# Second chunk's norms on GpSimd, the last chunk's projections one chunk later, and the third and fourth chunk's stacks turned by transposing DMAs

### Which function is being tuned?

```python
xn = layernorm(x)
q, k, v = xn @ Wq + bq, xn @ Wk + bk, xn @ Wv + bv
q_hat = q / (norm(q, axis=-1) + 1e-6)          # the same for k_hat
q_r, k_r = rope(q_hat * alpha * 4), rope(k_hat)
scores = where(causal, q_r @ k_r.T / 4, -inf)   # per head, 2048 x 2048
attn = softmax(scores)
y = (attn @ v) @ Wo + bo
ffn = rms_norm(silu(gate) * up) @ wq_p.T        # gate, up = xn @ wq_gu.T; wq_* ternary weights
out = x + y + ffn
```

### What was edited?

Three things. The sums of squares and the inverse square root of chunk 1's norms are computed by POOL ahead of its first mask; DVE takes over at the reciprocal. Projections 12 to 15, which stood between steps 11, 13, 15 and 17 of chunk 1, stand after steps 1, 3, 5 and 9 of chunk 2. The turns of chunks 2 and 3 leave the plan of PE and DVE; SP issues eight transposing DMAs for each of the two chunks instead, behind the y transfers of pass 1 of the chunk before, and PE waits for all of them at the chunk's start. With the turns gone, `normalise(c, 0)` has a place of its own in the plan, two steps before the chunk's end.

```diff
-T_LEFT = [10, 8, 6, 4, 2]
+N_LEFT = 2
+TDMA = 2 * BPC * 16
-Q_STEP = {11: 12, 13: 13, 15: 14, 17: 15}
+Q_STEP = {1: 12, 3: 13, 5: 14, 9: 15}
@@ attention_plan
-        if c == 1 and n - first[c] in Q_STEP:
+        if c == 2 and n - first[c] in Q_STEP:
             plan.append(("Q", Q_STEP[n - first[c]]))
         if 0 < c < NCH - 1:
-            left = first[c + 1] - 1 - n
-            if left in T_LEFT:
-                plan.append(("T", c + 1, UNITS[T_LEFT.index(left)]))
+            if first[c + 1] - 1 - n == N_LEFT:
+                plan.append(("N", c))
@@ sync
                     sp.dma_start(yden[half, i // 2, :], yraw[1:128:2, i % 2, :]).then_inc(y_in[i % 2], 16)
+                    if i == 1 and 0 < c < NCH - 1:
+                        for k in range(2):
+                            sp.wait_ge(stack_ready, 2 * (c + 1) + 2 - k)
+                            for n in range(BPC):
+                                cols = slice(CH * (c + 1) + BLK * n, CH * (c + 1) + BLK * (n + 1))
+                                if k == 0:
+                                    sp.dma_start_transpose(kst[:, :, cols], qs_rows[:, n, HEADS * ROWS:KSLOT * ROWS]).then_inc(turned_in, 16)
+                                else:
+                                    sp.dma_start_transpose(qst[:, (c + 1) % 2, :, BLK * n:BLK * (n + 1)],
+                                                           qs_rows[:, n, 0:HEADS * ROWS]).then_inc(turned_in, 16)
@@ gpsimd
             values(0)
+            def scale_1():
+                pool.wait_ge(squared, 2 * BPC)
+                for k in range(2):
+                    sq_k = squares_1[k][:, :, 0:QK].rearrange("p n (h d) -> p n h d", d=D)
+                    half = [t[:, 2 * QKH * k:2 * QKH * (k + 1)].rearrange("p (n h) -> p n h", n=2) for t in (psq, py)]
+                    add = nc.gpsimd.tensor_tensor
+                    for w, (src, dst) in ((8, (sq_k, sq_k)), (4, (sq_k, sq_k)), (2, (sq_k, sq_k))):
+                        link(add(dst[:, :, :, 0:w], src[:, :, :, 0:w], src[:, :, :, w:2 * w], ALU.add))
+                    link(add(half[0], sq_k[:, :, :, 0], sq_k[:, :, :, 1], ALU.add))
+                link(nc.gpsimd.tensor_scalar(py[:, :], psq[:, :], 1e-30, None, ALU.max))
+                root = proot[:, :]
+                link(nc.gpsimd.tensor_scalar(root.bitcast(i32), py[:, :].bitcast(i32), -0.5, float(0x5f3759df), ALU.mult, ALU.add))
+                link(nc.gpsimd.tensor_scalar(py[:, :], py[:, :], -0.5, None, ALU.mult))
+                for _ in range(3):
+                    link(nc.gpsimd.tensor_tensor(pa[:, :], root, root, ALU.mult))
+                    link(nc.gpsimd.tensor_tensor(pb_[:, :], pa[:, :], py[:, :], ALU.mult))
+                    link(nc.gpsimd.tensor_scalar(pa[:, :], pb_[:, :], 1.5, None, ALU.add))
+                    link(nc.gpsimd.tensor_tensor(root, pa[:, :], root, ALU.mult))
+                link(nc.gpsimd.tensor_tensor(pa[:, :], psq[:, :], root, ALU.mult))
+                nc.gpsimd.tensor_scalar(pscale[:, :], pa[:, :], 1e-6, None, ALU.add).then_inc(pscale_ready, 1)
+            scale_1()
             pool.wait_ge(xh_ready, PAIRS)
-                if kind == "c" and c == 1 and i == RATIO - 1:
+                if kind == "c" and c == 2 and i == 0:
                     values(NCH - 1)
@@ vector
-                elif c == 1:
-                    dve.wait_ge(squared, 2 * BPC)
-                    for k in range(2):
-                        ins = nc.vector.tensor_reduce(...)
-                    link(ins)
@@ rope_a
+                if c == 1:
+                    dve.wait_ge(pscale_ready, 1)
+                    link(nc.vector.reciprocal(n2[:, :], pscale[:, :]))
+                else:
                     ...
@@ rope_c
-                    dve.wait_ge(turned, NT * c)
+                    dve.wait_ge(turned, NT * min(c, 2))
+                    if c == NCH - 1:
+                        dve.wait_ge(turned_in, TDMA)
@@ vector, the plan
-                        normalise(c - 1, 0)
+                        normalise(0, 0)
                 elif e[0] == "S":
                     if e[1] == 0:
-                        squares(1)
                         rope_a(1)
                         rope_b(1)
+                elif e[0] == "N":
+                    normalise(e[1], 0)
@@ tensor, start of a chunk
                     if c < 2:
                         pe.wait_ge(turned_out_act, 2 * (c + 1))
+                    else:
+                        pe.wait_ge(turned_in, TDMA * (c - 1))
```

More of the change, by code:

```diff
@@ L175, in layer_kernel @@
         nvy = sb("nvy", [128, BPC * QKH], f32)
+        psq, pscale = sb("psq", [128, BPC * QKH], f32), sb("pscale", [128, BPC * QKH], f32)
+        pa, pb_, py, proot = [sb(f"pn{k}", [128, BPC * QKH], f32) for k in range(4)]
         rstd = sb("rstd", [128, NBLK], f32)
@@ L232, in layer_kernel @@
         turned_out = sem("turned_out")
+        turned_in = sem("turned_in")
         turned_out_act = sem("turned_out_act")
@@ L249, in layer_kernel @@
         big_ready = sem("big_ready")
+        pscale_ready = sem("pscale_ready")
         shift_ready = sem("shift_ready")
@@ L675, in squares @@
                     link(nc.vector.tensor_reduce(n2[:, 0:NH], flat(rb), AX.X, ALU.add))
-                elif c == 1:
-                    dve.wait_ge(squared, 2 * BPC)
-                    for k in range(2):
-                        ins = nc.vector.tensor_reduce(
-                            n2[:, 2 * QKH * k:2 * QKH * (k + 1)].rearrange("p (n h) -> p n h", n=2),
-                            squares_1[k][:, :, 0:QK].rearrange("p n (h d) -> p n h d", d=D), AX.X, ALU.add)
-                    link(ins)
                 else:
@@ L692, in rope_a @@
                 rows = qkv_v[:, BPC * c:BPC * (c + 1), 0:QK]
[L693 to L699, removed]
+                if c == 1:
+                    dve.wait_ge(pscale_ready, 1)
+                    link(nc.vector.reciprocal(n2[:, :], pscale[:, :]))
+                else:
+                    link(nc.vector.tensor_scalar(nvy[:, :], n2[:, :], 1e-30, None, ALU.max))
+                    root = rb[:, 0:NH]
+                    rsqrt(root, nvy[:, :], nva[:, :], nvb[:, :])
+                    link(nc.vector.tensor_tensor(nva[:, :], n2[:, :], root, ALU.mult))
+                    link(nc.vector.tensor_scalar(nvb[:, :], nva[:, :], 1e-6, None, ALU.add))
+                    link(nc.vector.reciprocal(n2[:, :], nvb[:, :]))
                 n2n = n2[:, :].rearrange("p (n h) -> p n h", n=BPC)
```

### What did one profiled run look like?

One profiled execution on the slowest core, in us unless ns is written; L12 is line 12 of the kernel. 1 busy time (PEld: TensorE's weight loads), 2 busy tenths in 40 slices (PEclk: granted clock), 3 DMA queues, 4 the chain that ended last, 5 costly groups with the idle time before them and its releaser, 6 DMA issues.

```text
span 432.4 us, 7579 instructions
## 1 busy us (share of the span) xinstructions
PE 385.5 (89%) x2916; PEld 155.1 (36%) x2916; DVE 283.5 (66%) x584; ACT 333.6 (77%) x422; POOL 139.1 (32%) x195
## 2 busy tenths in 40 slices
PE   4778868799998999998979989999999899999994
PEld 4455314124432142212222321211223466666664
DVE  4869895997526409997154399997412766666665
ACT  1277866796797979998979999999999555656560
POOL 5640375065045040303020050200202344545452
PEclk9889988699999999999999999999999999999998
DMA  6600002000100000111000002120000000101011
GB/s 164 171 0 2 3 27 74 3 0 2 49 26 4 27 2 0 50 51 43 7 9 21 24 26 73 50 73 2 26 2 0 26 0 2 49 2 51 0 49 50
DMA packets 15563, 13.37 MB, mean 31 GB/s; under 512 B 6048, under 2 KB 12960, under 8 KB 15520
## 3 DMA queue, kind: packets, MB, share of 16 engines
q1 hardware_dynamic: 14944, 12.59, 9.4%
q10 hardware_dynamic: 576, 0.21, 0.2%
HBM read 6.50 MB, written 2.10 MB: 20 GB/s over the span
## 4 chain that ended last, share of the span: by engine, by line
PE 40%; ACT 26%; DVE 18%; issue 12%; POOL 2%; DMA 1%; POOLq 0%; DVEq 0%; ACTq 0%
ACT probs L589 25%; PE pp L1181 12%; PE pp L1134 9%; PE pp L1113 5%; PE pp L1197 5%; PE pp L1069 3%; DVE yden L792 2%; PE pp L988 2%; POOL probs L487 2%; DVE rb L349 1%; DVE ra L354 1%; DMA x<-in_L_attn_x_dram 1%; DVE ra L359 1%; PE pp L1037 1%; DVE ra L704 1%
## 5 line engine op out<-in xcount | busy, mean ns | idle before, releaser
L589 ACT ACTIVATE probs<-pp 128x1024 f32<-128x1024 f32 x272 | 253.1, 1123 | 25.5 <-PE pp L1113 25.1
L1134 PE MATMUL pp<-probs,vst 128*32 128x512 f32 (+3 forms) x1280 | 150.1, 551 | 10.0 <-POOL probs L487 5.6
L487 POOL TENSOR_SCALAR_AFFINE_SELECT probs<-probs 128x256 f32<-128x256 f32 (+1 forms) x112 | 55.5, 514 | 232.9 <-ACT probs L589 230.2
L1113 PE MATMUL pp<-stacks 64*128 64x512 f16 (+3 forms) x640 | 97.9, 357 | 16.7 <-ACT probs L589 5.0
L1113 PEld LDWEIGHTS pp<-stacks 64*128 64x128 f16 x640 | 24.8, 94 | 133.4 <-ACT probs L589 102.4
L515 POOL TENSOR_TENSOR probs<-probs 128x512 f32<-128x512 f32 x28 | 42.7, 1526 | 35.7 <-ACT probs L610 35.5
L1181 PE MATMUL pp<-xh,qkv 128*128 128x512 f16 x128 | 48.5, 379 | 1.4 <-DVE probs L956 1.4
L1181 PE MATMUL pp<-xl,qkv 128*128 128x512 f16 x128 | 48.5, 379 | 0.0
L1134 PEld LDWEIGHTS pp<-probs,vst 128*32 128x32 f32 x1280 | 27.4, 109 | 58.7 <-issue 41.7
L601 ACT ACTIVATE probs<-pp 128x512 f32<-128x512 f32 x32 | 19.1, 597 | 30.7 <-PE pp L1181 30.5
L956 DVE TENSOR_TENSOR probs<-probs,pp 128x512 f32<-128x512 f32 x32 | 21.9, 685 | 20.3 <-ACT probs L601 17.4
(11 more groups left out here) (142 smaller groups left out, 387.7 us busy)
## 6 DMA issues: line engine op xcount, KB each, us to landing
x<-in_L_attn_x_dram SPq DMA_DIRECT2D x4, 512.0 KB, 5.6
w<-in_L_ffn_w_gate_up_dram SPq DMA_DIRECT2D x8, 256.0 KB, 2.9
ynum<-yraw SPq DMA_DIRECT2D x16, 128.0 KB, 2.7
yden<-yraw SPq DMA_DIRECT2D x16, 128.0 KB, 2.8
out_dram<-x SPq DMA_DIRECT2D x3, 512.0 KB, 2.9
w<-in_L_ffn_w_proj_dram SPq DMA_DIRECT2D x4, 256.0 KB, 2.9
out_dram<-x SPq DMA_DIRECT2D x4, 128.0 KB, 1.8
wqkv<-in_L_attn_Wq_dram SPq DMA_DIRECT2D x1, 256.0 KB, 6.3
```

Source lines behind the costliest of these rows:

```text
L487: nc.gpsimd.affine_select(out=d, in_=d, compare_op=ALU.is_ge, fill=0.0, base=0, pattern=[[0, d.shape[1]], [1, BLK]], channel_multiplier=-1 ...
L589: nc.scalar.activation(probs_v[:, n % PRING, 2 * p:2 * p + 2, :], pair(SLOT[("S", n, p)])[:, :, :], ACT.Exp, scale=exp_scale).then_inc(pro ...
L1113: ins = mm(pair(SLOT[u])[:, j, col:col + CH - q0], kst[rows, i, BLK * s:BLK * (s + 1)], qst[rows, c % 2, RATIO // 2 * i + p, q0:CH], start ...
L1134: ins = mm(acc(i)[32 * r:32 * r + 32, q0:CH], vst[:, s, i, :], probs_v[:, n % PRING, bank, col:col + CH - q0], start=s == 0, stop=n == LAS ...
```

### How fast was the old version?

| | |
|---|---|
| time, median of 3 runs | 436.39 us (433.05 to 437.4) |
| the profiled execution's own time | 434.27 us |
| its span | 432.4 us |
| mean granted TensorE clock | 0.973 |
| PE busy | 385.5 us, 89% |
| ACT busy | 333.6 us, 77% |
| DVE busy | 283.5 us, 66% |
| POOL busy | 139.1 us, 32% |
| chain that ended last | PE 40%, ACT 26%, DVE 18%, issue 12% |
| L515, POOL add of 128x512 f32 | mean 1526 ns |
| L503, POOL add of 128x1024 f32 | 2.36 us |
| L399, ynum<-yraw, 128 KB | 2.7 us from issue to landing |
| out_dram<-x, 512 KB | 2.9 us from issue to landing |

### What happened to the run time?

| | before | changed |
|---|---|---|
| time, median of 4 runs each | 434.92 us (433.05 to 437.4) | 439.07 us (438.24 to 440.73) |
| the profiled execution's own time | 434.27 us | 439.57 us |
| its span | 432.4 us | 437.8 us |
| mean granted TensorE clock | 0.973 | 0.965 |

The account below looks back on a forecast made before the run. DVE was taken to bound chunk 0 and chunk 1's first half, nearly full PE and ACT the rest; terms of -3, -7, +4 and -1 us sum to -7 us, giving 429 us, range 421 to 438.

Parts of the forecast that it names:

- Chunk 1, second half, -7 us: Second half of chunk 1: five turns and two projections with their bias leave PE, so 7 us less.
- Chunk 0, -3 us: Chunk 0 and chunk 1's DVE-bound half: norms on POOL free DVE of 3.3 us, PE follows, 3 us less.
- Chunk 2, +4 us: Chunk 2: the turns leave (-3.5 us), four projections come (+7.5 us), so 4 us more.
- The chunk starts, -1 us: Two chunk starts: the waits for the last turn's copy go, 1 us less.
- The way to a slower kernel that the prediction named: Chunk 2's start: transposing DMAs land some 30 us after issue, PE stands 15 us, 443 us; slower by over 1%: 0.16.

### Why was the prediction wrong?

The forecast was 429 us, 7 us less; measured were 439.07 us, 4.2 us more than the kernel before. Its terms, one by one.

**The main cause.** The projections 12 to 15, moved from chunk 1 to chunk 2, make the changed kernel slower: put back into chunk 1 with all else of the change kept, the kernel took 430.55 us, and moved alone they took the kernel before from 436.39 to 442.41 us. In chunk 2 the four of them (1.56 us of PE and 0.33 us of bias each) cost 4.9 us: 88.5 us between the copies of the last sums of chunks 1 and 2, with them back in chunk 1 83.6. That was forecast. What wasn't is that chunk 1 gets no shorter without them, but 3.9 us longer (69.8 us for 65.9). There DVE's chain sets the pace, and the projections had filled PE's wait for it and held the masks back. Without them three things follow on each other. POOL's subtraction for `xl`, a tensor that only the feed-forward branch needs, starts at 102.75 us, in the middle of DVE's last addition of the rotation, which then takes 3.99 us and not 2.20. PE waits 5.96 us for the slot that DVE empties. And it comes back at the lower clock, 0.79 between 102 and 118 us, so sixteen matmuls take 1.93 us and not 1.07.

Two runs bear on this chain. With the four subtractions for `xl` one chunk later and no other edit the kernel took 430.95 us, 8.1 us less, PE waiting 1.79 us there at a clock of 1.00. That shows `xl` to be what makes chunk 1 long, but not its exact price: about 1.8 us of the gain come from a delay of DVE some 13 us earlier, which the kernel before has too. With the projections in chunk 1 but 6.2 us of their PE work left out, the kernel took 430.95 us against 430.55 with all of it. There PE waited 3.20 us and came back at the lower clock, but `xl` came 1.8 us behind the start of the last addition, which took 2.13 us. From the last copy of chunk 0 to the first scores of chunk 2 it needed 64.1 us, with the whole projections 63.1, the changed kernel 65.6. So, as far as these runs separate them, a wait with the lower clock behind it costs some 1.0 us up to there, and the collision most of the rest. The last 1.3 of the 3.9 us lie behind the start of chunk 2, where PE was at the lower clock again.

DVE and POOL hold each other up by whole instructions: an operation of 80 elements that takes 0.33 us took 2.08 us when it fell beside POOL's subtraction of 2.14 us. The Trainium skill's page SBUF — State Buffer, section "Who interferes with whom", has the rule: VectorE's second port pair is GpSimd's only one and an exclusive lock, a VectorE instruction with two inputs in SBUF contends with a GpSimd instruction that reads SBUF, and the order of issue decides who blocks. By that rule the trace agrees: in the changed kernel's chunk 1 all that was delayed by some 2 us had two inputs and stood beside a two-input operation of POOL's. In the kernel before, an operation with one input was held up as well: a TENSOR_SCALAR of 80 elements took 2.25 us beside POOL's addition, and 0.20 us elsewhere.

**Chunk 1, second half, -7 us: the failed step.** It added up the PE time of five turns and two projections and took it off the chunk. From the copy of the last pass of chunk 0 to that of the last pass of chunk 1 the trace has +1.6 us. Two errors. With nothing changed but the turns of chunks 2 and 3, done by DMA, leaving out 3.5 us of turns gave 2.3 us between the copies of the second and last pass (31.7 to 29.4 us), as the steps without them are bound by ACT, with two exponentials of 0.92 us each. And the sum stopped at "the two earlier projections bring nothing there, because DVE would bind": right about DVE, but it took waiting to be free, and left out what PE's earlier arrival moves (the masks, behind them `xl`) and what a wait of 6 us does to the clock.

**Chunk 0, -3 us: also wrong.** Measured with nothing changed but the norms of chunk 1, on POOL: nothing, ratio 0.9991 (0.9967 to 1.0015). POOL's operations were put at 11 to 12 us and took 15.8, and they ran beside DVE's rotation of chunk 0. The forecast had POOL idle and so free; it isn't free for DVE. In three kernels without the norms on POOL the first scores start at 45.95, 46.89 and 47.82 us, in five with them at 48.80 to 51.03. Of the changed kernel's 4.3 us some 1.7 us are DVE's slower chain beside POOL and 2.1 us the stretch behind it, with PE at a granted clock of 0.59. Chunk 0 then takes 22 us from its first scores and not 26.7, so the wait that was to go (2.98 us for a copy of sums) went, and the late start took it back.

**Chunk 2, +4 us.** Measured +4.4 us, but that the sum came out is luck: both its terms were too large by half or more. For the projections' 7.5 us the traces have 4.9, for the turns' 3.5 us about 1.6 saved (47.2 to 45.6 us between the copies of the first and last pass, with the DMAs the only change).

**The chunk starts, -1 us.** Not found. PE's gap at the start of chunk 2 was 0.39 and 1.37 us before and is 2.34 us now, that of chunk 3 1.91 and 2.24 us, all named "issue". And in the changed kernel PE came back from both gaps at the lower clock (sixteen matmuls in 1.93 us).

**The transposing DMAs.** The way to a slower kernel that the prediction named was transposing DMAs at a third of the plain rate, with PE waiting for them at the start of chunk 2. The time did end on that side, but not by them. Those of chunk 2 were all issued by 129.0 us, landed within 4.5 us, and PE asked for them at 135.7. As the only change they gave 430.16 us, a ratio of 0.9864 (0.9811 to 0.9917), the only part that gains.

What stays open: the ratios of the three parts alone, multiplied, make 1.0001, the whole change 1.0096. The intervals leave room for nearly nothing or for more than 1.5% between them, and no run settles it. What PE's wait of 5.96 us costs beside the collision isn't shown either, nor what `xl` one chunk later would give with the projections left in chunk 1.

### What carries over to other kernels?

Before taking work off an engine that waits for another, ask what that work did for the timing: here four projections filled TensorE's wait, kept its clock up, and kept a GpSimd operation off VectorE's critical chain. Price a moved piece at both ends and by what else it shifts, and look at GpSimd's order too: one line that moved four subtractions out of VectorE's busy chunk won back 8.1 us. "Idle" on GpSimd is no free room while VectorE's chain is the critical one.

### What did the runs show of the hardware?

- After an idle time of 1.79 us PE went on at the full clock (sixteen matmuls in 1.07 us), after 3.20 and 5.96 us at half of it (1.94 and 1.93 us). The Trainium skill's page TensorE: Matmul & The Clock Gate, section "What's actually happening", describes those two levels, 1.2 and 2.4 GHz; the trace agrees in the ratio. The length of the idle time alone didn't decide it: after 2.34 us at the start of chunk 2 the changed kernel went on at half the clock (four scores in 1.03 us), after 2.40 us at the same place the kernel with the projections back at the full one (0.61 us). The lower level lasted through 48 turns, from 43.23 to 48.5 us, in the changed kernel.
- A transposing DMA of 128x1024 or 128x512 f16 keeps the issuing queue for 1.3 us. The larger ones (256 KB) land after 3.3 us in the middle, the smaller ones (128 KB) after 2.8 us; the plain loads of 256 KB of feed-forward weights took 2.8 to 2.9 us, the plain transfers of a pass's sums, 128 KB each, 2.7 to 2.9. The Trainium skill's page Advanced Engine Details and Errata, section "X-Bar Transpose (TRN2)", has transposing DMAs as fast as regular ones; the trace about agrees for transfers of 128 and 256 KB.
- The sixteen transposing DMAs raised the packets from 15563 to 28364, and the changed kernel's trace names no wait of DVE or PE for them.
